# Loads in order of first use, the ternary scale and the gate product moved, in a three-stage decoder block on 8 cores

## Chip, cores and metric

One Trainium2 chip, all 8 cores. Each core computes 2 of the 16 sequences with the same program; nothing is exchanged. The metric is the device time in microseconds of the slowest core.

## What is computed

Cut to what matters here, for x of 16 x 128 x 256, everything in float32:

```python
# 1: a Mamba block (INTER 512, STATE 16, RANK 128, 4 convolution taps)
hidden, gate = split(layernorm(x) @ in_proj_w, 2)
u = silu(causal_conv(hidden, conv_w) + conv_b)
dt_in, B, C = split(u @ x_proj_w, [128, 144])
dt = softplus(dt_in @ dt_proj_w + dt_proj_b)
state = state * exp(dt * A) + (dt * u) * B          # a scan over time, per channel and state
x += ((sum_n(state * C) + u * D) * silu(gate)) @ out_proj_w
# 2: a WKV recurrence, with keys layernorm(x) and values ctx
x += wkv(w, u, layernorm(x), ctx)
# 3: a linear layer with ternary weights
scale = mean(abs(weight))
w = weight + (clip(round(weight / (scale + 1e-10)), -1, 1) * scale - weight)
x += layernorm(x) @ w.T + bias
```

## The kernel before

Everything is written out by hand: each engine has one program, run in order, and every dependence is a semaphore. The two sequences of a core (b = 0, 1) lie side by side in the free dimension, the 512 inner channels are four blocks of 128 (m = 0 to 3), the 16 states are n.

SyncE issues the loads in the order x0, vec (a small tile with all vectors), w_hid in two halves, w_ffn, w_x, w_dt, w_gate (L260 to L267), then waits for the B and C rows (bcT), stores the C rows and loads them back spread over the partitions (c_rep), and loads w_out and the rest. ScalarE issues x1 (L522).

TensorE: transposes of the normalised x; the hidden product (L351); gate_product(0) (L330, into PSUM bank 0); dt_low (L359, four blocks into one bank, each waiting for one block of u) and bc_rows (L365); in between a small product that sums the row sums of |w_ffn| over the partitions (L384, into bank 1); four dt_product (L371); spread(0) and spread(1) of B and C; start_y(0) (L412), which begins the output of sequence 0 in bank 0 with u * D; the transposes of dtu for m = 0, 1 (L426, first group); gate_product(1) into bank 1; the transposes for m = 2, 3 (second group). Then the ring: fill(k) puts the scan inputs of unit k into one of two halves of PSUM (L304, L307), add_up(k) adds the products with C to the output (L317).

VectorE: normalisation; the row sums of |w_ffn| (L703); nine convolution taps (L714, block 1 is done by GpSimd); the ternary scale and three passes over the ternary weights (L720 to L728, L770); dt_in (L731); per block a limit (L736), a time step (L741), an early input (L748) and a scan (L766) for state n = 0, called units 0 to 3; the copy of gate half 1 out of bank 1 (L801); then the scans of the ring from unit 4 on. Units 4 to 7 have 512 columns and those from 8 to the tail 1024. fill(k) waits for scan(k - 2).

ScalarE: first taps and the tap products of block 1 (L544), silu of u (L556), silu of gate half 0 straight from PSUM (L568), exp and ln of the time step (L593, L595), the decays (L575), copies of transposed dtu (L610) and scan inputs (L514), silu of gate half 1 behind the ring (L635).

GpSimd: dtu for m = 1 to 3 (L969), each in front of a product of states with C (L982), and the last two passes over the ternary weights after the ring.

Four places in the order of the programs matter for the change:

```python
            for m in range(1, MT):                     # VectorE, early scans, L785
                ...
                early_input(m)
                scan(m)
            ...
            dve.wait_ge(gate_mm, 2)                    # L800, right behind them
            for h in range(2):                         # TensorE, L417
                if h == 1:
                    pe.wait_ge(b_ok, 1)
                    gate_product(1)
```

## Time and profile before

| | us |
|---|---|
| timed, median of 3 runs (lowest, highest) | 100.04 (99.78, 100.21) |
| profiled execution: span of the slowest core (core 4) | 97.1 |
| profiled execution: spans of cores 0 to 7 | 96.0, 96.4, 95.1, 96.0, 97.1, 94.5, 94.5, 95.1 |
| timed median less profiled span | 2.94 |
| busy on core 4: TensorE, VectorE, GpSimd, ScalarE | 77.3, 75.7, 64.1, 62.2 |

A single time for the profiled execution is not recorded apart from its span, so the span is set beside the median. The page also has a chain that ended last (44% TensorE, 30% VectorE, 9% a load). Times in the rows further down are counted from the start of a core's span. In a timeline row the figures are the start, the time from the first start to the last end, and in brackets the idle time of the engine ahead of it with what ended it. A matmul in float32 is two passes, so a product of one block shows as x2.

### The profile page before, as it was taken

To read this page: it belongs to the slowest core of one execution; us is meant where nothing else is said; L and a number is where in the kernel's file an instruction comes from. 1 tells how busy PE (TensorE), PEld (TensorE's weight loads), DVE (VectorE), ACT (ScalarE), POOL (GpSimd) and SP (SyncE) were. 2 spreads that over 40 slices of the span, in tenths; PEclk is the share of its full clock that TensorE was granted. 3 is DMA by queue.
4 is the path that set the end of the run, shared out by engine and by line. 5 is a ranking of instruction groups with operands and counts; after the bars stand their busy time and mean duration, and the time that the engine had idled before them with its cause. 6 is when DMAs were issued, how large, how long until landed. Compare 5 with 4: busy or idle time off the path is not lost.

```text
span 97.1 us, 1461 instructions; the slowest of 8 cores (94.5 to 97.1 us)
## 1 busy us (share of the span) xinstructions
PE 77.3 (80%) x492; PEld 65.4 (67%) x492; DVE 75.7 (78%) x128; ACT 62.2 (64%) x142; POOL 64.1 (66%) x61
## 2 busy tenths in 40 slices
PE   5959359999839999888899999988499519729870
PEld 5848127466239989677799999977288219629630
DVE  4450994679866888999996999999963699999731
ACT  5368759369659999999999999992023415030230
POOL 6283899103983677599999699999990094927300
PEclk9999999999995899999999999999999995885999
DMA  2689600001398942000000000000000000000011
GB/s 73 131 199 270 230 9 0 0 7 45 68 298 311 305 109 65 0 0 0 7 3 0 0 0 7 0 0 0 0 0 0 0 0 7 0 0 0 0 54 54
DMA packets 4167, 5.47 MB, mean 56 GB/s; under 512 B 432, under 2 KB 3392, under 8 KB 4032
## 3 DMA queue, kind: packets, MB, share of 16 engines
q1 hardware_dynamic: 4016, 5.24, 19.1%
q10 hardware_dynamic: 144, 0.13, 0.4%
q8 instruction: 4, 0.07, 0.3%
q14 instruction: 3, 0.02, 0.1%
HBM read 5.10 MB, written 0.28 MB: 55 GB/s over the span
## 4 chain that ended last, share of the span: by engine, by line
PE 44%; DVE 30%; DMA 9%; issue 5%; POOL 4%; SPq 3%; ACT 1%; DVEq 0%; POOLq 0%
DVE state L766 15%; PE psum L304 11%; PE psum L317 9%; DMA w_gate<-in_proj_w 9%; PE psum L307 5%; PE psum L289 3%; POOL dtu L969 2%; PE psum L496 2%; PE psum L330 2%; PE psum L365 2%; PE psum L359 2%; PE psum L441 2%; POOL early L982 1%; DVE soft L736 1%; PE psum L371 1%
## 5 line engine op out<-in xcount | busy, mean ns | idle before, releaser
L982 POOL TENSOR_TENSOR state<-state,c_rep 128x1024 f32<-128x1024 f32 (+1 forms) x17 | 34.1, 2016 | 5.5 <-DVE state L766 5.3
L766 DVE TENSOR_TENSOR_SCAN state<-decay,psum 128x1024 f32<-128x1024 f32 (+1 forms) x19 | 34.4, 1828 | 2.7 <-ACT decay L575 1.1
L575 ACT ACTIVATE decay<-dt,A_neg 128x254 f32<-128x254 f32 x64 | 27.2, 499 | 0.9 <-DVE dt L741 0.9
L304 PE MATMUL psum<-diag_b,dtuT 128*128 128x128 f32 x120 | 21.5, 299 | 0.0
L304 PEld LDWEIGHTS psum<-diag_b,dtuT 128*128 128x128 f32 x120 | 18.6, 209 | 0.2
L317 PE MATMUL psum<-ident,state 128*128 128x128 f32 x120 | 15.9, 274 | 2.2 <-DVE state L818 1.2
L317 PEld LDWEIGHTS psum<-ident,state 128*128 128x128 f32 x120 | 13.5, 141 | 3.2 <-POOL state L982 1.7
L307 PE MATMUL psum<-ident,scan_in 128*128 128x128 f32 x60 | 14.4, 278 | 1.3 <-DVE state L766 1.3
L289 PE MATMUL psum<-ones 128*128 128x128 f32 x56 | 11.8, 396 | 1.0 <-DVE eps L679 1.0
L289 PEld LDWEIGHTS psum<-ones 128*128 128x128 f32 x56 | 11.4, 310 | 1.0 <-DVE eps L679 1.0
L514 ACT ACTIVATE scan_in<-dtuT,b_col 128x512 f32<-128x512 f32 x15 | 10.7, 717 | 0.2 <-PE psum L304 0.2
L307 PEld LDWEIGHTS psum<-ident,scan_in 128*128 128x128 f32 x60 | 8.0, 142 | 2.6 <-DVE state L766 2.5
L969 POOL TENSOR_TENSOR dtu<-dt,u 128x256 f32<-128x256 f32 x3 | 3.1, 1037 | 5.6 <-DVE dt L741 5.6
L330 PE MATMUL psum<-w_gate,xnT 128*128 128x512 f32 x8 | 3.9, 606 | 2.7 <-DMA w_gate<-in_proj_w 2.7
L644 ACT ACTIVATE z<-psum 128x256 f32<-128x256 f32 x4 | 1.4, 382 | 6.7 <-PE psum L325 6.7
L993 POOL TENSOR_TENSOR k_out<-ek,k_scale 128x256 f32<-128x256 f32 x2 | 1.9, 929 | 5.1 <-ACT ek L651 5.1
L505 ACT ACTIVATE logvar<-meanvar,eps 128x1 f32<-128x1 f32 x6 | 1.8, 294 | 5.2 <-DVE meanvar L670 2.8
L330 PEld LDWEIGHTS psum<-w_gate,xnT 128*128 128x128 f32 x8 | 1.4, 190 | 4.1 <-DMA w_gate<-in_proj_w 3.1
L714 DVE SCALAR_TENSOR_TENSOR conv<-psum,vec,conv 128x254 f32<-128x254 f32 (+2 forms) x9 | 3.9, 475 | 0.1
L441 PE MATMUL psum<-w_out,z 128*128 128x256 f32 x16 | 4.0, 384 | 0.0
L351 PE MATMUL psum<-xnT,w_hid 128*128 128x256 f32 x16 | 3.7, 384 | 0.4 <-DMA w_hid<-in_proj_w 0.4
L654 ACT ACTIVATE recip<-den 128x256 f32<-128x256 f32 x2 | 0.8, 417 | 4.8 <-DVE den L852 4.8
(129 smaller groups left out, 131.9 us busy)
## 6 DMA issues: line engine op xcount, KB each, us to landing
c_rep<-c_rows SPq DMA_DIRECT2D x1, 1152.0 KB, 11.9
w_hid<-in_proj_w SPq DMA_DIRECT2D x2, 256.0 KB, 5.6
w_gate<-in_proj_w SPq DMA_DIRECT2D x1, 512.0 KB, 9.0
c_rep<-c_rows SPq DMA_DIRECT2D x1, 512.0 KB, 7.1
w_out<-out_proj_w SPq DMA_DIRECT2D x1, 512.0 KB, 13.6
w_x<-x_proj_w SPq DMA_DIRECT2D x1, 320.0 KB, 8.1
w_ffn<-ffn_wT SPq DMA_DIRECT2D x1, 256.0 KB, 7.2
w_dt<-dt_proj_w SPq DMA_DIRECT2D x1, 256.0 KB, 8.3
```

Of the source, the lines that this page charges most:

```text
L289: nc.tensor.matmul(psum[:, bank, HID:HID + P], ones[:, :], ones[:, :], start=True, stop=True)
L304: last = nc.tensor.matmul(to, dtuT[:, b, cols], diag_b[:, (made - 1) % DIAGS, :], start=True, stop=True)
L307: last = nc.tensor.transpose(to, scan_in[:, by_act.index((n, b)) % INPUTS, cols], ident[:, :])
L317: last = nc.tensor.matmul(psum[:, b, m * P:(m + 1) * P], unit_states(k)[:, i * T:(i + 1) * T], ident[:, :], start=False, stop=True, is_tra ...
L330: last = nc.tensor.matmul(psum[:, b, :], xnT[:, c, b * T:(b + 1) * T], w_gate[:, c, :], start=(c == 0), stop=(c == CT - 1))
L441: last = nc.tensor.matmul(psum[:, 2 + b, 0:HID], z[:, m, b * T:(b + 1) * T], w_out[:, m, :], start=(m == 0), stop=(m == MT - 1))
L514: nc.scalar.activation(scan_in[:, i % INPUTS, :], dtuT[:, b, :], ACT.Copy, scale=b_col[:, b, n:n + 1]).then_inc(in_act, 1)
L575: nc.scalar.activation(to, dt[:, m, :].rearrange("p (b t) -> p b t", b=NB)[:, :, 1:T], ACT.Exp, scale=A_neg[:, m, n:n + 1]).then_inc(decay ...
L714: nc.vector.scalar_tensor_tensor(acc[:, :, j:T], hid[:, :, 0:T - j], taps[:, tap:tap + 1], acc[:, :, j:T], ALU.mult, ALU.add).then_inc(con ...
L766: nc.vector.tensor_tensor_scan(unit_states(k), by.rearrange("p c t -> p (c t)"), source, 0.0, ALU.mult, ALU.add).then_inc(scan_ok, 1)
L969: nc.gpsimd.tensor_tensor(dtu[:, k + 1, :], dt[:, k + 1, :], u[:, k + 1, :], ALU.mult).then_inc(dtu_ok, 1)
L982: nc.gpsimd.tensor_tensor(s, s, cs, ALU.mult).then_inc(prod_ok, 1)
```

## The change

- SyncE loads w_x and w_dt ahead of w_ffn, with w_gate last as before; vec is issued by ScalarE behind x1. VectorE normalises x before it uses vec.
- The row sums of |w_ffn| follow the convolution instead of going ahead of it. Their sum over partitions (TensorE) follows start_y(0). The two scale values are made by ternary_scale(), behind the early scans, and the three passes over the weights go one by one behind the scans of units 4, 5 and 6.
- gate_product(0) goes from the front of dt_low to a place behind spread(1). gate half 0 is copied out of PSUM by VectorE behind scan(0), and one silu behind the ring treats both halves.
- dt_low and bc_rows alternate, and the dt products follow without bc_rows between them. start_y(0) follows the first group of dtu transposes. gate_product(1) waits for tern_scale, since both use bank 1.

The passes of ternary_step(i) have the same operands as L726, L728 and L770.

```diff
@@ block.sync
             sp.dma_start(xin[:, 0, :], x[0]).then_inc(ld["x0"], 16)
-            sp.dma_start(vec[:, :], vectors).then_inc(ld["vec"], 16)
             for i, h in enumerate(halves):
                 sp.dma_start(w_hid[:, :, h], in_rows[:, :, h]).then_inc(ld[f"w_hid{i}"], 16)
-            sp.dma_start(w_ffn[:, :, :], ffn_wT.rearrange("(c p) o -> p c o", p=P)).then_inc(ld["w_ffn"], 16)
             sp.dma_start(w_x[:, :, :], x_proj_w.rearrange("(m p) n -> p m n", p=P)).then_inc(ld["w_x"], 16)
             sp.dma_start(w_dt[:, :], dt_proj_w).then_inc(ld["w_dt"], 16)
+            sp.dma_start(w_ffn[:, :, :], ffn_wT.rearrange("(c p) o -> p c o", p=P)).then_inc(ld["w_ffn"], 16)
             sp.dma_start(w_gate[:, :, :], in_rows[:, :, INTER:2 * INTER]).then_inc(ld["w_gate"], 16)
@@ block.tensor
-            pe.wait_ge(ld["w_gate"], 16)
-            gate_product(0)
             pe.wait_ge(ld["w_x"], 16)
-            dt_low(0)
-
-            pe.wait_ge(tern_sum, 1)
-            pe.wait_ge(consts_ok, 1)
-            nc.tensor.matmul(psum[:, 1, 0:1], ones[:, :], tern[:, 0:1], start=True, stop=True).then_inc(tern_total, 1)
-            for i in range(1, MT):
+            for i in range(MT):
                 dt_low(i)
-            bc_rows(0)
-            bc_rows(1)
+                bc_rows(i)
             pe.wait_ge(ld["w_dt"], 16)
             pe.wait_ge(dtin_ok, 1)
-            dt_product(0)
-            bc_rows(2)
-            bc_rows(3)
-            dt_product(1)
-            dt_product(2)
+            for m in range(MT - 1):
+                dt_product(m)
 
             pe.wait_ge(one_row_ok, 2)
             pe.wait_ge(bc_ok, 1)
             spread(0, 2).then_inc(b_spread, 1)
-            pe.wait_ge(tern_scale, 2)
...
             dt_product(3)
             spread(1, 3).then_inc(c_spread, 1)
+            pe.wait_ge(ld["w_gate"], 16)
+            gate_product(0)
+
             def start_y(b):
 
                 pe.wait_ge(diag_ok, MT)
-                pe.wait_ge(gate_pre, 1) if b else pe.wait_ge(gate_ok, 1)
+                pe.wait_ge(gate_pre, b + 1)
...
-            start_y(0)
-
             for h in range(2):
                 if h == 1:
+                    start_y(0)
+                    pe.wait_ge(tern_sum, 1)
                     pe.wait_ge(b_ok, 1)
+                    nc.tensor.matmul(psum[:, 1, 0:1], ones[:, :], tern[:, 0:1], start=True, stop=True).then_inc(tern_total, 1)
+                    pe.wait_ge(tern_scale, 2)
                     gate_product(1)
@@ block.scalar
             nc.scalar.dma_start(xin[:, 1, :], x[1]).then_inc(ld["x1"], 16)
+            nc.scalar.dma_start(vec[:, :], vectors).then_inc(ld["vec"], 16)
...
-            act.wait_ge(gate_mm, 1)
-            nc.scalar.activation(gate[:, 0, :], psum[:, 0, :], ACT.Silu).then_inc(gate_ok, 1)
...
-            act.wait_ge(gate_pre, 1)
-            nc.scalar.activation(gate[:, 1, :], gate[:, 1, :], ACT.Silu).then_inc(gate_ok, 1)
+            act.wait_ge(gate_pre, NB)
+            nc.scalar.activation(gate[:, :, :], gate[:, :, :], ACT.Silu).then_inc(gate_ok, 1)
@@ block.vector
+            for b in range(NB):
+                normalise(0, b, xin)
             dve.wait_ge(ld["vec"], 16)
             nc.vector.tensor_scalar(neg_rw[:, :], wkv_w, 0.0, -1.0, ALU.max, ALU.mult).then_inc(wkv_w_ok, 1)
             nc.vector.tensor_scalar(w_min[:, :], wkv_w, 0.0, None, ALU.min).then_inc(wkv_w_ok, 1)
-            for b in range(NB):
-                normalise(0, b, xin)
...
-            dve.wait_ge(ld["w_ffn"], 16)
-            nc.vector.tensor_reduce(tern[:, 0:1], w_ffn[:, :, :].rearrange("p c o -> p (c o)"), AX_X, ALU.add,
-                                    apply_absolute_value=True).then_inc(tern_sum, 1)
 
             for i, (m, j) in enumerate(TAPS):
...
-            dve.wait_ge(tern_total, 1)
-            nc.vector.tensor_scalar(tern[:, 1:2], psum[:, 1, 0:1], 1.0 / (HID * HID), None, ALU.mult).then_inc(tern_scale, 1)
...
+            dve.wait_ge(ld["w_ffn"], 16)
+            nc.vector.tensor_reduce(tern[:, 0:1], w_ffn[:, :, :].rearrange("p c o -> p (c o)"), AX_X, ALU.add,
+                                    apply_absolute_value=True).then_inc(tern_sum, 1)
+
+            def ternary_scale():
+                dve.wait_ge(tern_total, 1)
+                nc.vector.tensor_scalar(tern[:, 1:2], psum[:, 1, 0:1], 1.0 / (HID * HID), None, ALU.mult).then_inc(tern_scale, 1)
+                nc.vector.tensor_scalar(tern[:, 2:3], psum[:, 1, 0:1], 1.0 / (HID * HID), TERNARY_EPS,
+                                        ALU.mult, ALU.add).then_inc(tern_scale, 1)
+                dve.wait_ge(tern_scale, 2)
+                nc.vector.reciprocal(tern[:, 3:4], tern[:, 2:3]).then_inc(tern_scale, 1)
...
-            limit(0)
             dve.wait_ge(bc_mm, 1)
             nc.vector.tensor_copy(bcT[:, :], psum[0:2 * NSTATE, 7, 0:TOK]).then_inc(bc_ok, 1)
+            limit(0)
             limit(1)
...
             scan(0)
+            dve.wait_ge(gate_mm, 1)
+            nc.vector.tensor_copy(gate[:, 0, :], psum[:, 0, :]).then_inc(gate_pre, 1)
             for m in range(1, MT):
                 if m + 1 < MT:
                     time_step(m + 1)
...
+            ternary_scale()
             dve.wait_ge(gate_mm, 2)
             nc.vector.tensor_copy(gate[:, 1, :], psum[:, 1, :]).then_inc(gate_pre, 1)
...
                 scan(k)
+                if k - RING_FROM < 3:
+                    ternary_step(k - RING_FROM)
```

## Rows read from the trace of the kernel before

**Rows 1.** The page of the profile, its first line.

```profile
span 97.1 us, 1461 instructions; the slowest of 8 cores (94.5 to 97.1 us)
```

**Rows 2.** Timeline of TensorE, core 4: start us, us, engine, line, operation, tiles, count, idle before.

```profile
13.21 1.98 PE L330 MATMUL psum<-w_gate,xnT 128*128 128x512 f32 x4 [2.70 <-DMA w_gate<-in_proj_w]
15.03 0.59 PE L359 MATMUL psum<-u,w_x 128*128 128x256 f32 x2
...
18.05 0.70 PE L371 MATMUL psum<-dt_in,w_dt 128*128 128x256 f32 x2
18.68 1.05 PE L365 MATMUL psum<-u,w_x 128*32 128x256 f32 x4
19.66 1.13 PE L371 MATMUL psum<-dt_in,w_dt 128*128 128x256 f32 x4
...
22.68 1.16 PE L412 MATMUL psum<-diag,u 128*128 128x128 f32 x8
...
24.35 1.88 PE L330 MATMUL psum<-w_gate,xnT 128*128 128x512 f32 x4
28.29 0.68 PE L426 MATMUL psum<-ident,dtu 128*128 128x128 f32 x4 [2.06 <-POOL dtu L969]
```

**Rows 3.** Timeline of VectorE, core 4, up to 45 us.

```profile
9.88 0.69 DVE L703 TENSOR_REDUCE tern<-w_ffn 128x1 f32<-128x512 f32 x1 [3.50 <-DMA w_ffn<-ffn_wT]
10.48 4.08 DVE L714 SCALAR_TENSOR_TENSOR conv<-psum,vec,conv 128x254 f32<-128x254 f32 x9
...
16.23 0.49 DVE L726 TENSOR_SCALAR w_ste<-w_ffn,tern 128x512 f32<-128x512 f32 x1
...
18.79 0.48 DVE L736 TENSOR_SCALAR soft<-psum,vec 128x256 f32<-128x256 f32 x1 [0.79 <-PE psum L371]
...
20.80 0.48 DVE L741 SCALAR_TENSOR_TENSOR dt<-psum,vec,soft 128x256 f32<-128x256 f32 x1
...
23.23 1.05 DVE L766 TENSOR_TENSOR_SCAN early<-decay,early 128x256 f32<-128x256 f32 x1
24.21 0.45 DVE L741 SCALAR_TENSOR_TENSOR dt<-psum,vec,soft 128x256 f32<-128x256 f32 x1
...
28.78 0.69 DVE L766 TENSOR_TENSOR_SCAN early<-decay,early 128x256 f32<-128x256 f32 x1
29.39 0.67 DVE L801 COPY gate<-psum 128x512 f32<-128x512 f32 x1
...
37.49 2.29 DVE L766 TENSOR_TENSOR_SCAN state<-decay,psum 128x1024 f32<-128x1024 f32 x1 [0.34 <-ACT decay L575]
```

**Rows 4.** Timeline of ScalarE, core 4, up to 97 us.

```profile
10.91 0.46 ACT L544 ACTIVATE tap_products<-psum,vec 128x250 f32<-128x250 f32 x1
12.01 0.51 ACT L556 ACTIVATE u<-conv,vec 128x256 f32<-128x256 f32 x1 [0.64 <-DVE conv L714]
...
19.83 0.42 ACT L595 ACTIVATE soft<-soft 128x256 f32<-128x256 f32 x1
...
71.43 0.66 ACT L644 ACTIVATE z<-psum 128x256 f32<-128x256 f32 x2 [5.24 <-PE psum L325]
```

**Rows 5.** Timeline of GpSimd, core 4, up to 48 us.

```profile
25.12 1.19 POOL L969 TENSOR_TENSOR dtu<-dt,u 128x256 f32<-128x256 f32 x1
```

**Rows 6.** Timeline of VectorE, core 5, from 27 to 42 us.

```profile
27.78 0.69 DVE L766 TENSOR_TENSOR_SCAN early<-decay,early 128x256 f32<-128x256 f32 x1
...
31.88 1.22 DVE L766 TENSOR_TENSOR_SCAN state<-decay,psum 128x512 f32<-128x512 f32 x1 [0.19 <-PE psum L304]
...
34.92 2.29 DVE L766 TENSOR_TENSOR_SCAN state<-decay,psum 128x1024 f32<-128x1024 f32 x1 [0.34 <-PE psum L304]
```

**Rows 7.** Busy time by stretch, core 4; third column from the right: granted clock.

```profile
29.00:30.00 1.00, 1.00 (x6) 1.00 (x6) 1.00 (x2) 1.00 (x3) 0.45 (x1) 0.50 0.50 212
```

**Rows 8.** The same stretch on core 5.

```profile
29.00:30.00 1.00, 1.00 (x11) 1.00 (x11) 1.00 (x2) 1.00 (x3) 0.28 (x1) 1.00 0.92 227
```

**Rows 9.** Timeline of VectorE, core 0, up to 21 us.

```profile
12.20 2.67 DVE L714 SCALAR_TENSOR_TENSOR conv<-psum,vec,conv 128x254 f32<-128x254 f32 x6 [0.68 <-ACT conv L544]
```

More of the change, by code:

```diff
@@ L715, in _ @@
                                                ALU.mult, ALU.add).then_inc(conv_ok, 1)
-            dve.wait_ge(tern_total, 1)
-            nc.vector.tensor_scalar(tern[:, 1:2], psum[:, 1, 0:1], 1.0 / (HID * HID), None, ALU.mult).then_inc(tern_scale, 1)
-            nc.vector.tensor_scalar(tern[:, 2:3], psum[:, 1, 0:1], 1.0 / (HID * HID), TERNARY_EPS,
-                                    ALU.mult, ALU.add).then_inc(tern_scale, 1)
-            dve.wait_ge(tern_scale, 2)
-            nc.vector.reciprocal(tern[:, 3:4], tern[:, 2:3]).then_inc(tern_scale, 1)
-            dve.wait_ge(tern_scale, 3)
-            nc.vector.tensor_scalar(w_ste[:, :, :], w_ffn[:, :, :], tern[:, 3:4], 1.0, ALU.mult, ALU.min).then_inc(tern_ok, 1)
-            dve.wait_ge(tern_ok, 1)
-            nc.vector.tensor_scalar(w_ste[:, :, :], w_ste[:, :, :], -1.0, ROUND_MAGIC, ALU.max, ALU.add).then_inc(tern_ok, 1)
+            dve.wait_ge(ld["w_ffn"], 16)
[8 more added lines that the diff above has]
+                nc.vector.reciprocal(tern[:, 3:4], tern[:, 2:3]).then_inc(tern_scale, 1)
             dve.wait_ge(dtin_mm, 1)
@@ L767, in scan, with ternary_step @@
                                              0.0, ALU.mult, ALU.add).then_inc(scan_ok, 1)
-            dve.wait_ge(tern_ok, 2)
-            nc.vector.tensor_scalar(w_ste[:, :, :], w_ste[:, :, :], ROUND_MAGIC, tern[:, 1:2], ALU.subtract, ALU.mult).then_inc(tern_ok, 1)
-            limit(0)
+            def ternary_step(i):
+                if i == 0:
+                    dve.wait_ge(tern_scale, 3)
+                    nc.vector.tensor_scalar(w_ste[:, :, :], w_ffn[:, :, :], tern[:, 3:4], 1.0, ALU.mult, ALU.min).then_inc(tern_ok, 1)
+                elif i == 1:
+                    dve.wait_ge(tern_ok, 1)
+                    nc.vector.tensor_scalar(w_ste[:, :, :], w_ste[:, :, :], -1.0, ROUND_MAGIC, ALU.max, ALU.add).then_inc(tern_ok, 1)
+                else:
+                    dve.wait_ge(tern_ok, 2)
+                    nc.vector.tensor_scalar(w_ste[:, :, :], w_ste[:, :, :], ROUND_MAGIC, tern[:, 1:2],
+                                            ALU.subtract, ALU.mult).then_inc(tern_ok, 1)
             dve.wait_ge(bc_mm, 1)
             nc.vector.tensor_copy(bcT[:, :], psum[0:2 * NSTATE, 7, 0:TOK]).then_inc(bc_ok, 1)
+            limit(0)
             limit(1)
@@ L794, in gated @@
                 dve.wait_ge(tail_sum[b], MT // 2)
-                dve.wait_ge(gate_ok, b + 1)
+                dve.wait_ge(gate_ok, 1)
                 cols = slice(ms[0] * P, (ms[-1] + 1) * P)
                 nc.vector.tensor_tensor(zT[:, b, cols], psum[:, b, cols], gate[:, b, cols], ALU.mult).then_inc(zT_ok, 1)
+            ternary_scale()
             dve.wait_ge(gate_mm, 2)
```

## Prediction

> **What bounds the kernel now.** I read the page's first line, then the timeline of each engine up to 40 us. The slowest core spans 97.1 us, the fastest 94.5 [rows 1]. The timed median is 100.04 us, 2.94 above the profiled span; I keep that difference and forecast the change of the slowest core's span.
>
> Up to 13 us the order of the loads binds. TensorE has finished the hidden product and sits idle 2.70 us until w_gate lands; VectorE sat idle 3.50 us until w_ffn landed, and only then did the sum (0.69) and the nine convolution taps (4.08) run [rows 2, 3]. From 13.2 to 23 us TensorE issues without a gap: gate product, dt_low, bc_rows, dt products. Then VectorE and GpSimd pass the blocks to each other (time step, dtu, early scan), and TensorE is idle again, 2.06 us, until GpSimd's last dtu is there at 28.29 [rows 2]. From the scan of unit 8 (L766, the first 128x1024 scan) on, the rest is a rigid tail: 97.1 - 37.49 = 59.6 us on core 4, 94.5 - 34.92 = 59.6 us on core 5 [rows 1, 3, 6]. So everything comes down to one number: when scan(8) starts.
>
> The two cores differ in what lies ahead of it. From scan(3) to scan(8), core 4 takes 37.49 - 28.78 = 8.71 us, core 5 only 34.92 - 27.78 = 7.14 [rows 3, 6]. The reason is the granted clock behind the idle stretch: 0.50 (1.2 GHz) on core 4, 1.00 (2.4 GHz) on core 5 [rows 7, 8]. The price of the low clock there is 1.57 us.
>
> **Part 1, loads and start.** w_hid is issued one place (0.47 us at most) earlier, and the normalisation no longer stands behind vec. TensorE's first hidden product waited on both; I take 0.25 us, bounds 0 and 0.47. ScalarE's second queue entry (vec) costs it one issue ahead of a table load that nobody waits for at once: nothing. Issuing is the small part of a load here: TensorE waited 2.70 us for the bytes of w_gate, the last of SyncE's list [rows 2]. The Trainium skill (DMA: Bandwidth & Descriptors, "Issuing engines are not separate DMA queues") says that another issuing engine saves only the time to issue; by that the start could gain one issue and no more, which leaves the sum as it is.
>
> **Part 2, the dt path starts earlier.** Before, dt_low(0) was queued behind the gate product, at 15.03 [rows 2]. After, it waits for w_x and the first silu. ScalarE's last tap product starts at 10.91; less 0.25, plus a slot of 0.38, plus a silu of 0.51, gives 11.6 [rows 4]. The convolution loses the wait for w_ffn and the sum ahead of it: its last four taps now follow ScalarE's fourth first tap and end near 12.6 rather than 14.56, and the last silu near 13.2 [rows 3, 4].
> TensorE now alternates dt_low and bc_rows. A K=128 pair with the switch behind it takes 18.68 - 18.05 = 0.63, four bc_rows passes 19.66 - 18.68 = 0.98, so a single bc_rows pair about 0.53; a block takes 1.16 [rows 2]. dt_low(3) starts at 11.6 + 3 x 1.16 = 15.08, ends 0.6 later; the copy to dt_in (0.42) is hidden by bc_rows(3); dt_product(0) starts at 16.25 instead of 18.05, 1.80 earlier. u is no longer the bound, on core 4. On core 0 the taps ran until 12.20 + 2.67 = 14.87 with no w_ffn in their way [rows 9]: there the last silu ends about 15.3 and costs 0.25 against this sum.
> limit(0) follows 0.74 behind dt_product(0), at 17.0. From limit(0) to the end of its logarithm was 20.25 - 18.79 = 1.46 [rows 3, 4]; so time_step(0) runs at 18.5 instead of 20.80. That is 2.3 earlier: before, VectorE was held by dt_product(1), which no longer stands behind two bc_rows.
>
> **Part 3, gate copy inside the early scans.** VectorE goes on as before to scan(0), 2.43 later: 20.93, ending 21.98 [rows 3]. Then it waits for gate_product(0). TensorE reaches that at 16.25 + 0.45 + 3.02 = 19.72 (from 19.66 to 22.68 the same sequence ran before) and ends it 1.9 later, at 21.65 [rows 2]: no stall, with 0.25 us to spare. Queued behind this wait are time_step(2), early_input(1) and scan(1), and GpSimd behind them, so each tenth beyond the margin would count. The copy itself costs 0.60 of VectorE (0.67 less overlap). time_step(2) then ends at 22.96; GpSimd, which before reached dtu(2) at 25.12, 0.46 after the time step's end, could have reached it at 22.82 and now does at 23.05 [rows 3, 5]. The early gain is thus 2.07 us, and scan(3) ends at 29.47 - 2.07 = 27.40. Bounds of this gain: 1.5 (late u, a stall of 0.3) and 2.5.
>
> **Part 4, the wait that was added.** This decides. TensorE, in front of gate_product(1) and of the second group of dtu transposes, now waits for tern_scale, and VectorE makes tern_scale in ternary_scale(), which stands in its program behind scan(3). Before, gate_product(1) ran at 24.35, inside TensorE's idle time, and the transposes went at 28.29 as soon as dtu(3) was there [rows 2]. After, dtu(3) is there at about 26.1, but the transposes queue behind: scan(3) ends 27.40, two small VectorE operations and the wake-up 0.2, gate_product(1) 1.82 (13.21 to 15.03 for four passes). They start at 29.42, which is 1.13 later than before. Waiting behind them: ScalarE's copy to dtuT, every ring fill, every later scan. The gain of 2.07 is gone, and 1.13 more.
>
> **Part 5, ternary passes in the ring.** Three passes leave 16.2 to 18.0 us, where VectorE had time, and go behind scan(4), (5) and (6). One costs 0.49, 0.42 as a slot: 1.26. In the ring's start VectorE is idle 0.19 before scan(6) and 0.34 before scan(8) on an undisturbed core [rows 6], and overlap of ends and starts hides about 0.07 twice more. That leaves 0.60, bounds 0.3 and 1.26.
>
> **Part 6, the rest.** ScalarE's early silu of one gate half is gone from idle time: nothing. The joined silu behind the ring takes about half a microsecond more; ScalarE sits idle for 5.24 us behind it, until the z transposes, so it costs nothing [rows 4]; if that cover failed it would cost 0.5. c_rep and w_out are issued about 3 us earlier, and all weights have landed by 13.2: nothing.
>
> **Sum.** At the full clock: 29.42 + (7.14 + 0.49, from transposes to scan(8)) + 0.60 = 37.65, against 37.49. With the low clock, 1.57 more: 39.22, or +1.73. Which one holds for the slowest core? TensorE's idle stretch grows from 2.06 us to about 3.6 (from near 23.9, behind start_y(0), to 27.6). With the shorter one the clock had fallen on core 4 and not on core 5; with the longer it should fall on most cores, and the slowest sets the time. Forecast: 100.04 + 1.73 = 101.8 us.
> The Trainium skill (TensorE: Matmul & The Clock Gate, "What's actually happening") says that the gate sets the clock by how busy the array has recently been. The rows of cores 4 and 5 agree, in that the fall came behind the idle stretch; by that rule all eight cores tend to the slower case.
>
> **Rivals.**
> A, not slower: the clock is back, or still full, when TensorE restarts, because the longer idle stretch takes up the time at the low clock. Then core 4's 1.57 is saved, and the sum above gives 37.65 and 100.2 us. For it: core 5 kept 1.00 behind the same 2.06 us. Against: it must hold on all eight cores. It decides from the point where under a tenth of the 1.57 is left on the slowest.
> B, slower still: TensorE runs at 1.2 GHz in the dt chain too, because it now idles between the hidden product and u. The 0.25 us margin of the gate copy is gone, and a price like 1.57 is paid once more, less what the idle time hides: 103.1 us. Against: core 4's 2.70 us idle at 13.2 was followed by passes of the usual length [rows 2].
> C, the reordering doesn't free the start: w_x or w_hid lands late or u does, and the early gain falls from 2.07 to about 1.2: 102.6 us.
> D, faster than before: the early gain reaches 2.5 and rival A holds too: 99.8 us or a little under.
>
> **How the numbers follow.** Forecast (101.0 to 102.4) 0.62, A 0.13, B 0.09, C 0.11, D 0.05. The range must reach A and C and leaves out most of B and D: 100.2 to 102.9 us. About 0.5% is what a measurement of this kernel can tell from no change (99.5 to 100.5): faster 0.03, same 0.15, slower 0.82.
>
> **What would show it.** In the profile after: dt_low(0) near 11.6 and time_step(0) near 18.5 (parts 1, 2); no idle VectorE ahead of the gate copy near 22 (part 3); gate_product(1) between scan(3) and the second L426 group, TensorE idle some 3.6 us ahead of it, the L426 group near 29.4 (part 4); scan(8) near 39.2, and 59.6 us from there to the end. If scan(8) is near 37.6 it is A. If TensorE's wait for tern_scale is short, part 4 and with it the forecast is wrong.

## Result and profile after

The changed kernel takes 106.91 us in the median (106.54 to 107.17, 4 runs) against 100.06 us (99.78 to 100.21, 4 runs) for the kernel before: a ratio of 1.068, 95% interval 1.062 to 1.073. The forecast was 101.8 us, range 100.2 to 102.9. The direction came out, the size did not: 6.85 us slower where 1.8 was forecast, and 4.0 us outside the range. In most launches of the experiments further down some cores ran at a mean granted clock near 0.80 and took longer, whatever the kernel, so kernels are compared there by the other cores.

The first line of the page of the kernel after, to be set beside [rows 1]. Its slowest core is core 6, so the timelines here are of core 6 where nothing else is said.

```profile
span 104.8 us, 1461 instructions; the slowest of 8 cores (102.0 to 104.8 us)
```

Timeline of TensorE, core 6, after (start, length, engine, line, operation, tiles, count, idle before); it answers to [rows 2].

```profile
7.10 4.96 PE L350 MATMUL psum<-xnT,w_hid 128*128 128x256 f32 x16
13.47 0.67 PE L358 MATMUL psum<-u,w_x 128*128 128x256 f32 x2 [1.41 <-ACT u L549]
...
21.71 1.98 PE L329 MATMUL psum<-w_gate,xnT 128*128 128x512 f32 x4
...
24.71 1.13 PE L402 MATMUL psum<-diag,u 128*128 128x128 f32 x8 [0.51 <-DVE gate L784]
25.68 0.28 PE L410 MATMUL psum<-tern,ones 128*128 128x1 f32 x2
29.86 3.53 PE L329 MATMUL psum<-w_gate,xnT 128*128 128x512 f32 x4 [3.90 <-DVE tern L713]
33.19 0.79 PE L418 MATMUL psum<-ident,dtu 128*128 128x128 f32 x4
```

The added wait is the 3.90 in brackets: TensorE has nothing to do from 25.96 until VectorE, behind scan(3), has written tern_scale. The four passes of gate_product(1) behind it take 3.53 us, where the four of gate_product(0) took 1.98 at 21.71. The granted clock says why. Busy time by stretch on core 6 (third column from the right: granted clock), beside [rows 7, 8]:

```profile
31.00:32.00 1.00, 1.00 (x2) 0.34 (x1) 0.00 (x0) 0.00 (x0) 0.00 (x0) 0.50 1.07 348
```

0.50 is the 1.2 GHz level, behind 3.90 us without work. The transposes that open the ring start at 33.19, and at 31.6 to 32.1 on the other seven cores.

Timeline of VectorE, core 6, after; it answers to [rows 3, 6].

```profile
20.49 0.48 DVE L729 SCALAR_TENSOR_TENSOR dt<-psum,vec,soft 128x256 f32<-128x256 f32 x1 [0.58 <-ACT soft L586]
...
27.12 1.23 DVE L754 TENSOR_TENSOR_SCAN early<-decay,early 128x256 f32<-128x256 f32 x1
...
28.76 0.94 DVE L754 TENSOR_TENSOR_SCAN early<-decay,early 128x256 f32<-128x256 f32 x1
29.62 0.13 DVE L712 TENSOR_SCALAR tern<-psum 128x1 f32<-128x1 f32 x1
...
34.98 1.22 DVE L754 TENSOR_TENSOR_SCAN state<-decay,psum 128x512 f32<-128x512 f32 x1 [0.85 <-PE psum L303]
36.12 0.46 DVE L760 TENSOR_SCALAR w_ste<-w_ffn,tern 128x512 f32<-128x512 f32 x1
36.49 1.49 DVE L811 TENSOR_SCALAR diag_b<-ident,b_col 128x128 f32<-128x128 f32 x2
37.91 1.21 DVE L754 TENSOR_TENSOR_SCAN state<-decay,psum 128x512 f32<-128x512 f32 x1
...
40.48 0.46 DVE L766 TENSOR_SCALAR w_ste<-w_ste,tern 128x512 f32<-128x512 f32 x1
40.86 1.29 DVE L811 TENSOR_SCALAR diag_b<-ident,b_col 128x128 f32<-128x128 f32 x1
...
43.20 0.25 DVE L811 TENSOR_SCALAR diag_b<-ident,b_col 128x128 f32<-128x128 f32 x1
43.80 2.29 DVE L754 TENSOR_TENSOR_SCAN state<-decay,psum 128x1024 f32<-128x1024 f32 x1 [0.34 <-PE psum L303]
```

The passes (L760, L766) are short, 0.46 us each. What is long is the little scaling behind two of them: diag_b (L811) takes 1.49 for two and 1.29 for one, while the same operation alone at 43.20 takes 0.25. In front of diag_b there is no idle time; the stall hides inside the instruction's own length. What it meets stands in the timeline of GpSimd, core 6, after:

```profile
27.07 0.72 POOL L972 TENSOR_TENSOR dtu<-dt,u 128x256 f32<-128x256 f32 x1
...
36.34 1.36 POOL L985 TENSOR_TENSOR state<-state,c_rep 128x512 f32<-128x512 f32 x1 [5.84 <-DVE state L754]
39.26 2.80 POOL L985 TENSOR_TENSOR state<-state,c_rep 128x512 f32<-128x512 f32 x2 [1.55 <-DVE state L754]
```

GpSimd's product of the scan's state runs 36.34 to 37.70, and the diag_b pair, begun at 36.49, ends just behind it. Before the change diag_b stood right behind the scan and began just ahead of GpSimd. VectorE and then GpSimd, core 4, before:

```profile
31.92 0.46 DVE L810 TENSOR_SCALAR diag_b<-ident,b_col 128x128 f32<-128x128 f32 x2
...
35.58 0.26 DVE L810 TENSOR_SCALAR diag_b<-ident,b_col 128x128 f32<-128x128 f32 x1
```

```profile
32.15 1.37 POOL L982 TENSOR_TENSOR state<-state,c_rep 128x512 f32<-128x512 f32 x1 [1.87 <-DVE state L766]
...
35.75 1.28 POOL L982 TENSOR_TENSOR state<-state,c_rep 128x512 f32<-128x512 f32 x1 [0.66 <-DVE state L766]
```

The pass has taken this slot. From scan(4) to scan(8) it is 43.80 - 34.98 = 8.82 us, on every core 8.81 or 8.82, where it was 5.95 to 6.77 before.

At the other end of the span, the last products of TensorE, core 6, after (L488), and the same on core 7:

```profile
97.57 1.28 PE L488 MATMUL psum<-w_ste,x3T 128*128 128x256 f32 x4 [0.47 <-ACT x3T L652]
...
99.75 2.07 PE L488 MATMUL psum<-w_ste,x3T 128*128 128x256 f32 x4 [0.47 <-ACT x3T L652]
```

```profile
96.22 1.13 PE L488 MATMUL psum<-w_ste,x3T 128*128 128x256 f32 x4 [0.47 <-ACT x3T L652]
...
98.04 1.13 PE L488 MATMUL psum<-w_ste,x3T 128*128 128x256 f32 x4 [0.47 <-ACT x3T L652]
```

On core 6 the two L488 groups take 0.15 + 0.94 = 1.09 us longer. From scan(8) to the end it is 61.0 us there and 59.5 on core 7, as on every core before (59.4 to 59.7).

The forecast's sum against core 6, step by step:

| us | forecast | core 6 | difference |
|---|---|---|---|
| scan(3) ends | 27.40 | 29.70 | +2.30 |
| from there to the transposes | 2.02 + 1.57 | 3.49 | -0.10 |
| transposes to scan(8) | 7.63 + 0.60 | 10.61 | +2.38 |
| scan(8) to the end of the span | 59.6 | 61.0 | +1.4 |
| median less profiled span | 2.94 | 2.11 | -0.83 |
| sum | 101.8 | 106.9 | +5.1 |

Core 6 is slow at both ends, with a long hidden product and a long tail. Core 7 has neither, and its span of 102.0 us is still 3.1 above the forecast's 98.9 (101.8 - 2.94). From the transposes to scan(8) it takes 10.84 us there and 10.4 to 11.0 on all eight cores, against 8.23 in the forecast: that row is missed on every core.

### The profile page after: what moved, and what is told of

It is laid out like the page before. It is cut to its first block, busy times and chain, and to the rows that moved or that the text cites. A ratio compares the mean times of both kernels' runs of the same rounds, so it can differ in the third digit from the quotient of the medians.

```text
span 104.8 us, 1461 instructions; the slowest of 8 cores (102.0 to 104.8 us)
## 1 busy us (share of the span) xinstructions
PE 81.5 (78%) x492; PEld 65.3 (62%) x492; DVE 79.0 (75%) x129; ACT 62.0 (59%) x141; POOL 62.6 (60%) x61
## 4 chain that ended last, share of the span: by engine, by line
PE 45%; DVE 39%; issue 7%; ACT 4%; DMA 3%; DVEq 0%; ACTq 0%
DVE state L754 14%; PE psum L303 9%; PE psum L316 9%; PE psum L350 5%; PE psum L306 4%; PE psum L329 3%; PE psum L488 3%; DMA xin<-x 3%; DVE early L754 3%; PE psum L358 2%; DVE diag_b L811 2%; PE psum L364 2%; PE psum L433 2%; DVE p L845 2%; DVE num L855 1%
## 5 line engine op out<-in xcount | busy, mean ns | idle before, releaser
L303 PE MATMUL psum<-diag_b,dtuT 128*128 128x128 f32 x120 | 20.1, 281 | 2.3 <-DVE diag_b L811 2.3
L303 PEld LDWEIGHTS psum<-diag_b,dtuT 128*128 128x128 f32 x120 | 17.1, 191 | 3.0 <-DVE diag_b L811 1.4
L288 PE MATMUL psum<-ones 128*128 128x128 f32 x56 | 11.3, 381 | 1.0 <-DVE eps L670 1.0
L288 PEld LDWEIGHTS psum<-ones 128*128 128x128 f32 x56 | 10.7, 292 | 1.0 <-DVE eps L670 1.0
L329 PE MATMUL psum<-w_gate,xnT 128*128 128x512 f32 x8 | 5.5, 829 | 3.9 <-DVE tern L713 3.9
L811 DVE TENSOR_SCALAR diag_b<-ident,b_col 128x128 f32<-128x128 f32 x13 | 5.5, 426 | 0.0
L350 PE MATMUL psum<-xnT,w_hid 128*128 128x256 f32 x16 | 5.0, 477 | 0.1
L972 POOL TENSOR_TENSOR dtu<-dt,u 128x256 f32<-128x256 f32 x3 | 2.2, 726 | 4.4 <-DVE dt L729 4.4
L350 PEld LDWEIGHTS psum<-xnT,w_hid 128*128 128x128 f32 x16 | 3.9, 251 | 1.0 <-issue 0.4
```

Of the source, the lines that this page charges most:

```text
L288: nc.tensor.matmul(psum[:, bank, HID:HID + P], ones[:, :], ones[:, :], start=True, stop=True)
L303: last = nc.tensor.matmul(to, dtuT[:, b, cols], diag_b[:, (made - 1) % DIAGS, :], start=True, stop=True)
L329: last = nc.tensor.matmul(psum[:, b, :], xnT[:, c, b * T:(b + 1) * T], w_gate[:, c, :], start=(c == 0), stop=(c == CT - 1))
L350: last = nc.tensor.matmul(psum[:, 2 + m, 0:TOK], w_hid[:, c, m * P:(m + 1) * P], xnT[:, c, :], start=(c == 0), stop=(c == CT - 1))
L811: nc.vector.tensor_scalar(diag_b[:, ahead % DIAGS, :], ident[:, :], b_col[:, b, n:n + 1], None, ALU.mult).then_inc(diag_dve, 1)
```

## The experiments

How they are read: each kernel is judged by the mean span of its cores with a mean granted clock above 0.87, beside the same mean of the kernel before on the same chip. A launch takes 1.7 to 2.0 us more than its slowest core. Intervals are 95% and treat cores as independent, so they are somewhat too narrow. The kernel after has a mean of 103.4 us (32 cores, on its own chip); before has 96.0 to 96.5 on the four others, so a difference to after can hold up to some 0.5 us of the chip.

| kernel | mean of spans (cores) | before, same chip (cores) | difference |
|---|---|---|---|
| e1_scale_early | 98.5 (24) | 96.2 (40) | +2.3 ± 0.6 |
| e2_passes_in_wait | 100.9 (16) | 96.2 (40) | +4.7 ± 0.7 |
| e3_awake | 101.5 (22) | 96.2 (40) | +5.3 ± 0.7 |
| e4_diag_first | 103.2 (36) | 96.2 (40) | +6.9 ± 0.6 |
| b1_passes_in_ring | 99.2 (46) | 96.3 (84) | +2.9 ± 0.4 |
| b2_wait_only | 101.1 (46) | 96.3 (84) | +4.8 ± 0.4 |
| b12_both_causes | 104.0 (26) | 96.0 (50) | +8.0 ± 0.5 |
| v1_vec_back | 103.6 (40) | 96.3 (84) | +7.3 ± 0.4 |
| f1_combined | 95.4 (38) | 96.3 (84) | -0.85 ± 0.4 |
| f3_rows_apart | 96.4 (26) | 96.0 (50) | +0.4 ± 0.5 |
| f4_rows_apart_vec | 96.5 (32) | 96.0 (50) | +0.5 ± 0.5 |
| f5_last_pass_later | 95.7 (32) | 96.5 (66) | -0.8 ± 0.4 |

My theory after the result: the loss has two parts, the wait for tern_scale (with the low clock it brings) and the stall of VectorE behind GpSimd. The rivals: something else of the change costs it (late vec, wider silu, the gate copy), or the parts hide one another. The first four kernels change the kernel after.

**The wait.** The kernel after, with ternary_scale() early:

```diff
                 early_input(m)
                 scan(m)
+                if m == 1:
+                    ternary_scale()
...
-            ternary_scale()
             dve.wait_ge(gate_mm, 2)
```

> The changed kernel with one call moved: VectorE makes the two scale values behind scan(1) instead of behind scan(3). The wait theory: TensorE's wait for tern_scale (3.9 us idle) kept gate_product(1) out of idle time; it will now start near 25 instead of 28.3 to 29.9, the second group of dtu transposes starts when GpSimd's dtu(3) is there (near 27), and the time falls by 3.4 (the wait alone) to 5.0 us (with the low clock gone): 101.9 to 103.5 us. Rival, the VectorE theory (the ring passes alone decide): at most 1 us less, 106 us.

Timeline of TensorE, core 5:

```profile
24.78 1.98 PE L329 MATMUL psum<-w_gate,xnT 128*128 128x512 f32 x4 [0.53 <-DVE tern L713]
26.60 0.60 PE L418 MATMUL psum<-ident,dtu 128*128 128x128 f32 x4
```

The product runs at 24.78 at the full clock, the transposes are no longer behind scan(3), which ends at 28.02 on this core, and the mean falls by 4.9 us against after. From scan(4) to scan(8) it stays at 8.80, with diag_b at 1.48 and 1.29: the two causes are separate.

**The stall.** The passes stand in VectorE's wait for gate_product(1) instead:

```diff
             ternary_scale()
+            for i in range(3):
+                ternary_step(i)
             dve.wait_ge(gate_mm, 2)
...
-                if k - RING_FROM < 3:
-                    ternary_step(k - RING_FROM)
```

> The changed kernel with the three passes over the ternary weights taken out of the ring and put directly behind ternary_scale(), where VectorE waits 3.4 us for gate_product(1). Stall theory (a diag_b of VectorE that stands behind a pass finds GpSimd in its product and waits for the end of it, 1.0 us each time, twice): scan(4) to scan(8) falls from 8.8 to about 6.0 us, the diag_b instructions are all near 0.25 us, and the time falls by about 2.9 to 104.0 us. Rival (the passes cost only their own slots, as in the prediction): 0.6 us less, 106.3 us.

Timeline of VectorE, core 4:

```profile
31.08 0.49 DVE L766 TENSOR_SCALAR w_ste<-w_ste,tern 128x512 f32<-128x512 f32 x1
33.34 0.69 DVE L804 COPY gate<-psum 128x512 f32<-128x512 f32 x1 [1.78 <-PE psum L329]
34.74 1.22 DVE L754 TENSOR_TENSOR_SCAN state<-decay,psum 128x512 f32<-128x512 f32 x1 [0.71 <-PE psum L303]
35.88 0.45 DVE L813 TENSOR_SCALAR diag_b<-ident,b_col 128x128 f32<-128x128 f32 x2
```

diag_b is back at 0.45 for two; the passes end 1.78 us before the wait does, so they cost nothing there. scan(4) to scan(8) takes 40.74 - 34.74 = 6.00, and the mean is 2.45 under after.

**The clock alone.** Matmuls without use fill the idle time; the wait stays:

```diff
                     nc.tensor.matmul(psum[:, 1, 0:1], ones[:, :], tern[:, 0:1], start=True, stop=True).then_inc(tern_total, 1)
+                    pe.wait_ge(c0_ok, 1)
+                    keep_awake(16, 3)
                     pe.wait_ge(tern_scale, 2)
```

> The changed kernel with 16 extra 128x128 products of ones on TensorE (results unused) in its idle time ahead of gate_product(1). Clock theory: the granted clock stays 1.00, gate_product(1) takes 1.9 instead of 3.5 us, the restart is 1.6 to 1.9 us earlier relative to scan(3): about 105.2 us. Rival (the low clock is hidden by the waits of VectorE behind it): under 0.5 us, 106.5 to 107.

Timeline of TensorE, core 6:

```profile
24.27 3.82 PE L288 MATMUL psum<-ones 128*128 128x128 f32 x32
28.33 1.98 PE L329 MATMUL psum<-w_gate,xnT 128*128 128x512 f32 x4 [0.24 <-DVE tern L715]
30.15 0.60 PE L420 MATMUL psum<-ident,dtu 128*128 128x128 f32 x4
```

The same product behind the same wait takes 1.98 instead of 3.53. From the end of scan(3) (28.16) to the transposes it is 1.99 us, where the forecast had 2.02 for the full clock, and the mean is 1.9 under after.

**Who stalls whom.** diag_b first, then the pass:

```diff
                     ahead += 1
+                if 0 < k - RING_FROM <= 3:
+                    ternary_step(k - RING_FROM - 1)
                 scan(k)
-                if k - RING_FROM < 3:
-                    ternary_step(k - RING_FROM)
```

> The changed kernel with the order in the ring turned round: diag_b first, then the pass, then the scan. Stall theory: the diag_b instructions are short again (0.25 us), and a pass over the weights now shows about 1.4 us instead of 0.46, since it is the one that meets GpSimd's product; the time stays within 1 us of 106.9, 106.0 to 107. Rival (the long diag_b is something of the instruction itself, its operands or its buffer): the diag_b stays at 1.3 to 1.5 us for the pair wherever it stands, and the passes stay at 0.46.

Timeline of VectorE, core 4:

```profile
34.57 0.46 DVE L811 TENSOR_SCALAR diag_b<-ident,b_col 128x128 f32<-128x128 f32 x2
34.94 1.50 DVE L760 TENSOR_SCALAR w_ste<-w_ffn,tern 128x512 f32<-128x512 f32 x1
```

The stall has moved from diag_b to the pass: whichever stands second behind the scan pays about 1 us. Two launches with all eight cores above 0.87 took 105.8 and 106.5 us, hardly less than after: the order among the two does not help, while the place outside the ring's start did (e2_passes_in_wait). No run took GpSimd's product away. That it is GpSimd which holds VectorE up rests on this exchange and on the ends of the long instructions, 37.98 and 42.15 on core 6 of after, each just behind the end of a product, 37.70 and 42.06.

**Each cause alone, put into the kernel before.** Passes behind scans 4, 5 and 6:

```diff
-            dve.wait_ge(tern_scale, 3)
-            nc.vector.tensor_scalar(w_ste[:, :, :], w_ffn[:, :, :], tern[:, 3:4], 1.0, ALU.mult, ALU.min).then_inc(tern_ok, 1)
-            dve.wait_ge(tern_ok, 1)
-            nc.vector.tensor_scalar(w_ste[:, :, :], w_ste[:, :, :], -1.0, ROUND_MAGIC, ALU.max, ALU.add).then_inc(tern_ok, 1)
...
-            dve.wait_ge(tern_ok, 2)
-            nc.vector.tensor_scalar(w_ste[:, :, :], w_ste[:, :, :], ROUND_MAGIC, tern[:, 1:2], ALU.subtract, ALU.mult).then_inc(tern_ok, 1)
...
                 scan(k)
+                if k - RING_FROM < 3:
+                    ternary_step(k - RING_FROM)
```

> Before, with only the three ternary passes moved behind scans 4, 5 and 6, as the change places them. Stall theory: each pass pushes the next diag_b scaling into GpSimd's running product; the pair takes 1.49 us instead of 0.46 and the single one 1.29 instead of 0.26; scan(4) to scan(8) goes from 6.0 to 6.7 to 8.8. The two passes ahead of dt_in leave the dt path and give back up to 1.0. Net +1.8 to +2.9: 101.8 to 102.9 us. Rival, the sum of the prediction (a pass costs 0.2 each there): 99.5 to 100.7 us, diag_b unchanged at 0.46 and 0.26.

Timelines of VectorE and of GpSimd, core 5:

```profile
29.61 1.21 DVE L762 TENSOR_TENSOR_SCAN state<-decay,psum 128x512 f32<-128x512 f32 x1
30.74 0.46 DVE L768 TENSOR_SCALAR w_ste<-w_ffn,tern 128x512 f32<-128x512 f32 x1
31.12 1.49 DVE L816 TENSOR_SCALAR diag_b<-ident,b_col 128x128 f32<-128x128 f32 x2
...
38.41 2.29 DVE L762 TENSOR_TENSOR_SCAN state<-decay,psum 128x1024 f32<-128x1024 f32 x1 [0.34 <-PE psum L304]
```

```profile
30.97 1.36 POOL L990 TENSOR_TENSOR state<-state,c_rep 128x512 f32<-128x512 f32 x1 [1.04 <-DVE state L762]
```

The rows of after, in a kernel that has nothing else of the change: 38.41 - 29.61 = 8.80 us from scan(4) to scan(8), +2.9 in the mean. Some 2.5 of it lie in that stretch (6.3 in the mean of before's cores); this is what the sum had at 0.60. The other 0.4 lie ahead of it: scan(3) ended 14.84 us after dt_low(0) instead of 14.44. So the two passes taken off the dt path gave nothing back, against my expectation of up to 1.0; what scan(3) waited for there was not looked into.

A wait of gate_product(1) for scan(3), and nothing else:

```diff
                     pe.wait_ge(b_ok, 1)
+                    pe.wait_ge(scan_ok, RING_FROM)
                     gate_product(1)
```

> Before, with one added wait and nothing else: the product of gate half 1 waits for scan(3), as the wait for ternary_scale() makes it do in after. Wait theory: the product starts at the end of scan(3) (about 29.5) instead of at 24.4, takes 1.9 us at the full clock or 3.5 at the low one, and the transposes behind it start at 31.4 to 33.1 instead of 28.3: +2.5 to +4.7 us on scan(8), so 102.6 to 104.8 us; 104 or more if the clock falls in the idle stretch as it did in after. Rival (the product has other cover, or scan(4) is held by something else): no change, 99.8 to 100.5.

Timeline of TensorE, core 4:

```profile
28.99 3.38 PE L330 MATMUL psum<-w_gate,xnT 128*128 128x512 f32 x4 [5.09 <-DVE early L767]
32.20 0.60 PE L427 MATMUL psum<-ident,dtu 128*128 128x128 f32 x4
```

Idle 5.09, then the low clock, and +4.8 in the mean; three launches with all eight cores above 0.87 took 103.9 to 105.2 us, a ratio of 1.052 (1.040 to 1.064). Not all of it need be the wait: the cores of the profiled launch take 59.4 to 61.8 us from scan(8) to the end, against 59.4 to 59.7 in before.

Both edits together:

> Before, with both causes and nothing else of the change: the three passes behind scans 4, 5 and 6, and gate_product(1) waiting for scan(3). b1 gave 99.2 against 96.3 us in the mean of the undisturbed cores (+2.9) and b2 101.1 (+4.8). If the two add up, 104.0 in the mean, and with the 0.85 us that f1_combined stands under before, they account for the whole of the change (103.4 in after). Rival: they overlap (a late scan(4) leaves time in which passes cost nothing), and the mean stays at 101.5 to 102.5; then something else of the change costs 1.5 to 2.5 us.

+8.0, where the parts alone give 2.9 + 4.8 = 7.7. Within the intervals they add up and neither hides the other. With the 0.85 us that the rest of the change gives back (f1_combined, below), 8.0 - 0.85 = 7.15 against the 6.9 to 7.4 that after stands above before accounts for the loss to within some 0.5 us.

**The late vec.** vec had gone behind x[1] on ScalarE's queue, and landed there 5.0 us after its issue on core 4; on SyncE's list it had taken 3.6 in the kernel before. Timeline of ScalarE, core 4, after:

```profile
6.16 0.26 ACT L521 ACTIVATE A_neg<-vec 128x64 f32<-128x64 f32 x1 [1.05 <-DMA vec<-vectors]
...
6.68 0.36 ACT L529 ACTIVATE xnT<-psum 128x256 f32<-128x256 f32 x1
```

> After, with the load of vectors back on SyncE's list behind x[0] and ahead of w_hid, and neg_rw and w_min back ahead of the normalise pair. Late-load theory: vec lands at 4.3 to 4.8 instead of 5.8 to 6.2, A_neg and e_w leave the way of the xnT copy, the hidden products start 0.2 to 0.4 us earlier (6.8 against 7.14), and all that follows comes earlier by that: 106.3 to 106.8 us. If the whole lateness of scan(3) in after came from this load: about 105.5. Rival: w_hid lands later by as much and nothing is gained: 106.9 to 107.3 us.

Timeline of ScalarE, core 4, of v1_vec_back:

```profile
4.77 0.24 ACT L521 ACTIVATE A_neg<-vec 128x64 f32<-128x64 f32 x1
...
5.84 0.38 ACT L529 ACTIVATE xnT<-psum 128x256 f32<-128x256 f32 x1 [0.55 <-PE psum L341]
```

The operations did leave the way of the copy to xnT, and on this core the copy comes 0.84 us earlier, then bound by the transposes. But the hidden products start at 7.17 in the mean of eight cores against 7.05 in after, and the mean span is 103.6 against 103.4: no gain, my expectation missed. The rival's number held; its reason, a late w_hid, did not show: on core 4 w_hid landed 4.3 us after its issue, against 5.1 to 6.4 in after.

**All causes away, the rest kept.** The total of |w_ffn| behind the second dt_low block, ternary_scale() and two passes ahead of the dt_in copy, the third behind the bcT copy, no wait in front of gate_product(1):

```diff
                 dt_low(i)
                 bc_rows(i)
+                if i == 1:
+                    pe.wait_ge(tern_sum, 1)
+                    nc.tensor.matmul(psum[:, 1, 0:1], ones[:, :], tern[:, 0:1], start=True, stop=True).then_inc(tern_total, 1)
...
             spread(0, 2).then_inc(b_spread, 1)
+            pe.wait_ge(tern_scale, 2)
...
-                    pe.wait_ge(tern_scale, 2)
                     gate_product(1)
...
+            ternary_scale()
+            ternary_step(0)
+            ternary_step(1)
             dve.wait_ge(dtin_mm, 1)
...
+            ternary_step(2)
             limit(0)
...
```

> After, with all three causes taken away at once and the moved loads, dt products and single silu kept: the total of |w_ffn| directly behind the second dt_low block, ternary_scale() and the first two passes ahead of the dt_in copy, the third behind the copy of bcT, gate_product(1) without a wait for ternary_scale() (the b transposes wait for it instead, as before the change). The theories together: scan(3) end to scan(8) falls from 14.1 to about 8.0 us, scan(4) to scan(8) from 8.8 to 6.0, the diag_b scalings take 0.46 x2 and 0.26 us; scan(3) ends up to 1.5 us later than in after because the passes stand on the dt path, so scan(8) starts at 36.5 to 37.5 on the slowest core against 43.8: 99.0 to 100.5 us. If a cause is missing from the account (the wider silu, the late vec), the time stays above 102.

Timeline of TensorE, core 4:

```profile
24.37 1.88 PE L329 MATMUL psum<-w_gate,xnT 128*128 128x512 f32 x4
26.64 0.63 PE L419 MATMUL psum<-ident,dtu 128*128 128x128 f32 x4 [0.39 <-POOL dtu L974]
```

From the end of scan(3) to scan(8) it takes 6.36 us, against 14.1 in after and 8.02 or 6.45 in before. The mean is 8.0 us under after and 0.85 under before. So what is left of the change (loads, dt products first, one silu), with the passes where this kernel has them, is worth about 0.85 us. A launch counts its slowest core, though, and in each of this kernel's eight launches some core was below 0.87: the medians of whole launches were 103.3 against 100.8 us for before. A gain over before is thus shown for cores above 0.87 only, and not for the time of a launch.

Three attempts to get more out of f1_combined gave nothing. The first puts bc_rows(3) behind dt_product(0) and spreads the passes, the second has the vec load back on SyncE's list too, the third is f1_combined with its last pass behind limit(1):

> The combined kernel f1_combined with the last bc_rows() behind dt_product(0) again (as before the change), only the first ternary pass ahead of the dt_in copy, the second between that copy and limit(0), the third behind limit(1), where VectorE waited 0.58 us for the logarithm. In f1_combined the four bc_rows of 0.62 us stood on the way to dt_in and the third pass (0.47) ahead of limit(0). Expected: limit(0) starts 0.6 to 0.8 us earlier after dt_low(0) (5.0 instead of 5.75), scan(3) ends 15.7 to 15.9 after dt_low(0) instead of 16.46, undisturbed cores at 94.7 +- 0.4 in the mean against 95.4. Rival: the row of B or the early scans set the end already, then 95.4 stays.

> f3_rows_apart with the vectors load back on SyncE's list behind x[0] and neg_rw and w_min back ahead of the normalise pair. v1_vec_back showed A_neg and e_w out of the way of the xnT copy, which then waits for the transposes: the hidden products start up to 0.3 us earlier. Expected: 0.0 to 0.3 us under f3_rows_apart in the mean of the undisturbed cores; nothing if the landing of w_hid sets the start.

> f1_combined with only the third ternary pass moved, from ahead of limit(0) to behind limit(1), where VectorE waits 0.58 us for the logarithm. f3_rows_apart lost because moving bc_rows(3) took away what TensorE did during the dt_in copy; here it stays. Expected: limit(0) no longer waits for the pass and follows dt_product(0) at once, 5.6 instead of 5.75 us after dt_low(0); scan(3) ends 16.2 to 16.4 after dt_low(0) (f1_combined 16.46), scan(3) to scan(8) 6.36 as there, undisturbed cores 0.9 to 1.2 us under before in the mean. Rival: the third pass now delays time_step(0) by what it had delayed limit(0), and nothing is gained over f1_combined (0.85 under before).

Timeline of TensorE, core 3, of f3_rows_apart:

```profile
16.87 0.67 PE L370 MATMUL psum<-dt_in,w_dt 128*128 128x256 f32 x2 [0.61 <-DVE dt_in L737]
17.47 0.62 PE L364 MATMUL psum<-u,w_x 128*32 128x256 f32 x2
```

bc_rows(3) had been running in the shadow of the dt_in copy; behind dt_product(0) it stands in the way of dt_product(1), and TensorE idles 0.61 instead. scan(3) ends 17.0 after dt_low(0) rather than 16.5. In f5_last_pass_later that distance stays at 16.45: the pass that no longer delayed limit(0) took its time elsewhere, its rival.

## Why the prediction was wrong

**Part 1, start: the base was one core's.** It took core 4's hidden product (6.81) and improved it by 0.25. Over eight cores the start was 7.18 before and is 7.05 after: 0.13 gained, half of what was said and within its bounds, but core 4 had been the earliest of before. Core 6 started at 7.10 where the sum had 6.56, 0.54 late.

**Part 2, dt path: right in its lengths, but it overlooked what the gate product had hidden.** dt_low(0) to time_step(0) took 20.49 - 13.47 = 7.02 on core 6, forecast 6.9. But dt_low(0) came at 13.47 and not 11.6 (11.8 to 12.5 on the other seven). On core 6 the hidden product takes 4.96 rather than 3.69. Before, six of the eight cores had a product of 4.5 us or more (5.11 on core 0) and it cost little: the gate product behind it still began at 12.2 to 13.0, on four of the six only after a wait for w_gate. By moving these the change took that cover away, and core 6 paid 1.27 for its long product. Rival C named a late u, at 102.6 us; it did happen on the slowest core, but alone it is far too small.

**Part 3, gate copy: right.** VectorE has no idle time in front of it. From time_step(0) to the end of scan(3) it took 9.21 us, forecast 8.9; the 0.3 more is in the early scans. The one at 27.12 takes 1.23 instead of 0.69: GpSimd's dtu began at 27.07, 0.05 us ahead of it. Before, on core 4, the scan began at 25.09 with 0.69, and GpSimd's dtu, 0.03 us behind it, took 1.19 [rows 5]:

```profile
25.09 0.69 DVE L766 TENSOR_TENSOR_SCAN early<-decay,early 128x256 f32<-128x256 f32 x1
```

**Part 4, the added wait: right, and so was the low clock.** 3.49 us from scan(3) to the transposes against 3.59 forecast, TensorE idle 3.90 against 3.6, the low clock worth 1.55 (3.53 less 1.98) against 1.57. That these two agree so closely is luck: 1.57 had been read from what follows the transposes, and 1.55 is the price on four other passes; e3_awake, which takes the low clock away, gives 1.9 in the mean. By the forecast's own figures the transposes would have started at 26.1 without the wait, so wait and clock were priced at 29.42 - 26.1 + 1.57 = 4.9; e1_scale_early gave 4.9 back and b2_wait_only cost 4.8. The wait is the larger cause of the loss, but it was forecast.

**Part 5, the passes: the step that failed.** It priced a pass by its own 0.42 to 0.49 us, less idle time: 0.60 in all, 1.26 at most. Measured, it is 2.8 in after (8.8 from scan(4) to scan(8), 6.0 with the passes taken out in e2_passes_in_wait) and 2.5 in before with nothing else changed (b1_passes_in_ring). The passes themselves cost about what was forecast, 2.8 less the two stalls of 1.03 being 0.7; what was not asked is what GpSimd does at that moment. The answer stood in the trace of before: the diag_b pair followed on scan(4) at once, at 31.92, and GpSimd's product came at 32.15. Whatever is put between pushes diag_b into it. The Trainium skill (SBUF — State Buffer, "Who interferes with whom") says that VectorE and GpSimd share a pair of ports held by one of them for a whole instruction, that a tensor_scalar can need it, that an operation of VectorE with two SBUF inputs contends with GpSimd's reads as well, and that the first to issue keeps the pair. e4_diag_first agrees, with 1.50 us for the pass and 0.46 for the pair once they change places, and so does the early scan above, an operation with two SBUF inputs. Weighed at part 5, this rule would have added the rest of GpSimd's product, 1.3 to 1.4 us long, to the pass or to the diag_b behind it.

**Part 6: held for the silu, not for the tail.** The wider silu costs nothing: on the cores of after with the shortest tails it is 59.5, as before. But the tail was not rigid: on core 6 it was 61.0 us, not 59.6, the last products being at half speed (granted clock 0.50 from 99 to 102 us), which is 1.09 of the 1.4. Five of the eight cores of after show a tail over 60 us, none of before's. It is not tied to the two causes, as f1_combined has a core with 60.8 too; b2_wait_only has 59.4 to 61.8. Why it comes was not tried, so the cause of these 1.4 us stays open.

**The base.** The 2.94 us between median and profiled span was taken as fixed. It is 2.11 after, and 1.7 to 2.0 between a launch and its own slowest core: the profiled execution of before was, it seems, about 1 us quicker than its usual launch. Its eight cores have a mean span of 95.6 us, those of before on the other chips 96.0 to 96.5. The smaller difference made the miss 0.83 less, by luck.

**The rivals.** A (100.2) needed a full clock on all cores and fell. B, a low clock in the dt chain, did not come: the passes at 21.71 take their usual 1.98. D fell with A. C had the right mechanism for the start of core 6 only. No rival had VectorE held up by GpSimd, so the range, made of bounds for the pieces that were listed, could not reach 106.9.

## What to carry to other kernels

Before an operation is put into a free-looking gap of VectorE, lay the timeline of GpSimd beside it: price it by what it pushes behind GpSimd's next start, not by its own length, and look for the stall inside instruction lengths, since it shows no idle time. A wait in front of one product in an in-order queue is paid by all that queues behind it, and once more by the clock if the engine idles meanwhile; ask for the value a few operations earlier or keep the wait behind the work. When work is moved away, ask what it was hiding, on every core and not only on the one profiled as slowest.

## What the runs showed of the hardware

- A tensor_scalar of VectorE on 128x128 took 0.26 us alone and 1.29 when GpSimd's 128x512 product had begun just before it; one on 128x512 took 0.46 and 1.50. A scan of 128x256 with both inputs in SBUF took 0.69 and 1.23; GpSimd's own product, coming second, 1.19 instead of 0.73. The scans of the ring, whose source is in PSUM, stayed at 1.21 beside GpSimd's products.
- Four passes of 512 columns took 1.98 us at a granted clock of 1.00 and 3.3 to 3.8 at 0.50, behind 3.9 to 5.1 us without work; behind 3.82 us of matmuls without use they took 1.98. The idle 2.06 us of before had led to either [rows 7, 8].
- The hidden product took 3.69 us on some cores and 4.5 to 6.5 on others, before and after the change and in the experiments, with its first passes at up to 0.77 instead of 0.38 us. On core 6 of after the granted clock is 1.00 in all stretches of it. What makes these passes long stays open.
